# A column of ones in the second normalised rows: biases folded into weights, slice sums taken from the token product

## The edit

The second normalised rows `xn` get 255 computed columns and a constant column of ones in place of the last one. A normalised row sums to zero, so its last value is minus the sum of the others: the last row of each weight is subtracted from all its rows, and the bias takes the place of the last row. This is done for `wxs` in the first stage (one more product and two VectorE instructions) and for `W_fx` in the main pass (`fold_fx`, once, with its loads now there). The logits then need no bias added: the minimum and the exponentials read them in PSUM, those of the last tile in the bank `p_acc`. The last column of the token product is the sum of the slice weights, so the running sum `sw_sum` and its product with ones go, as do the bias products of the token stage. The logits' bank is now held until the exponentials are done, so the transpose of the slice weights stands at step 40 (before 47), the token product at 47 (before 43), the logits at 27 (before 26).

```diff
-        if n == S_ADD:
-            if ends(t, general) and t == TILES - 1:
-                dve.wait_ge(summed, CHUNKS)
-            else:
+            nc.vector.tensor_scalar(xn[:, k, 0:D - 1], sx[:, k, HG:ROW - 1], mv[:, 0:1], dev[:, 1:2], ALU.subtract, ALU.mult).then_inc(xn_ok, 1)
+        if n == S_MIN:
+            from_lg, to_least, _, _ = softmax_in(t, general)
+            if not (ends(t, general) and t == TILES - 1):
                 behind(dve, ex_ok, t)
             dve.wait_ge(lg_ps, t + 1)
-            nc.vector.tensor_tensor(softmax_in(t, general)[0], p_lg[:, :], bfull[:, :], ALU.add).then_inc(lg_ok, 1)
...
-        if n == S_SUM:
-            dve.wait_ge(sum_ok, t + 1)
-            dve.wait_ge(sw_ok, t + 1)
-            nc.vector.tensor_tensor(sw_sum[:, :], sw_sum[:, :], sw[:, :], ALU.add).then_inc(sum_ok, 1)
...
-    S_XT, S_XTC, S_LG, S_ADD, S_MIN, S_EXP = 23, 24, 26, 28, 29, 30
-    S_INV, S_REAL, S_SW, S_SUM, S_TOK, S_SWT, S_SWTC, S_OUT = 35, 36, 37, 39, 43, 47, 48, 50
+    S_XT, S_XTC, S_LG, S_MIN, S_EXP = 23, 24, 27, 29, 30
+    S_INV, S_REAL, S_SW, S_SWT, S_SWTC, S_TOK = 35, 36, 37, 40, 41, 47
...
-            return last_lg, least[:, 1, :], last_ex, tot[:, 1, :]
-        return lg[:, :], least[:, 0, :], ex[:, :], tot[:, 0, :]
+            return p_acc[:, :], least[:, 1, :], last_ex, tot[:, 1, :]
+        return p_lg[:, :], least[:, 0, :], ex[:, :], tot[:, 0, :]
...
     # logits, TensorE
-                    behind(pe, lg_ok, t)
+                    if not (ends(t, general) and t == TILES - 1):
+                        behind(pe, ex_ok, t)
...
-                        behind(pe, swT_ok, t if general else t - 1)
+                        behind(pe, swT_ok, t)
...
     # transpose of the slice weights, TensorE
-            elif not general:
-                pe.wait_ge(lg_ok, t + 2)
+            else:
+                pe.wait_ge(sw_ok, t + 1)
                 behind(pe, swT_ok, t)
...
+    def fold_fx(dve):
+
+        dve.wait_ge(fx_in, 16 * (DH + 2))
+        nc.vector.tensor_tensor(wfx[:, :, :], wfx[:, :, :], sx[:, 5:6, 0:HG].to_broadcast((P, DH, HG)), ALU.subtract).then_inc(fx_ok, 1)
+        dve.wait_ge(fx_ok, 1)
+        nc.vector.scalar_tensor_tensor(out=wfx[:, DH - 1, :], in0=sx[:, 6, 0:HG], scalar=ident[:, P - 1:P], in1=wfx[:, DH - 1, :],
+                                       op0=ALU.mult, op1=ALU.add).then_inc(fx_ok, 1)
...
     # end of the main pass, TensorE
-            for j in range(4):
-                e = nc.tensor.matmul(p_x[:, j:j + 1], sw_sum[:, j * P:(j + 1) * P], ones[:, 0:1], start=True, stop=True)
-            e.then_inc(total_ps, 1)
-            for _ in range(8):
-                nc.tensor.matmul(p_acc[:, 0:P], ident[:, :], ident[:, :], start=True, stop=True)
+            for _ in range(6):
+                nc.tensor.matmul(p_x[:, 0:P], ident[:, :], ident[:, :], start=True, stop=True)
...
     # token stage
-            nc.vector.tensor_copy(nrow[:, :], p_b[0:1, :]).then_inc(el, 1)
...
-                m = nc.tensor.matmul(p_b[0:1, j * P:(j + 1) * P], tn[:, j, D:D + 1], ident[:, :], start=True, stop=True)
...
-                    nc.tensor.matmul(p_c[0:C, own], wfx[:, h, own], tT[:, h, own], start=(h == 0), stop=False)
-                m = nc.tensor.matmul(p_c[0:C, own], bfx[:, own], nrow[:, own], start=False, stop=True)
+                    m = nc.tensor.matmul(p_c[0:C, own], wfx[:, h, own], tT[:, h, own], start=(h == 0), stop=(h == DH - 1))
```

More of the change, by code:

```diff
@@ L106, in program @@
         tok = sb(whole, "tok", [P, 4, D])
-        tok_sum = sb(whole, "tok_sum", [P, 4])
+        wfx = sb(whole, "wfx", [P, DH, HG])
         mix = sb(whole, "mix", [P, 4, D])
@@ L122, in program @@
                         b_slice, temp, table, starts, ident, ones, acc, idx, srcs, keys, w_sb, start_row, flag,
-                        bfull, wxs, slT)
+                        wxs, slT)
             release()
@@ L126, in program @@
                 main_pass(nc, scope, sb, ps, sem, passed, x, dst, typ, table, sums, mid, ident, ones, acc, idx,
-                          srcs, keys, w_sb, start_row, flag, bfull, wxs, slT, tok, tok_sum)
+                          srcs, keys, w_sb, start_row, flag, wxs, slT, tok, w_fx, b_fx, wfx)
             release()
@@ L134, in program @@
             with ExitStack() as inner:
-                token_stage(nc, inner, sb, ps, sem, w_fx, b_fx, w_q, w_k, w_v, w_out, ident, tok, tok_sum, mix,
+                token_stage(nc, inner, sb, ps, sem, wfx, w_q, w_k, w_v, w_out, ident, tok, mix,
                             b_out, mid, bo, bo_in, sl, sl_in)
@@ L145, in prepare @@
 def prepare(nc, scope, sb, ps, sem, passed, x, src, dst, typ, w_rel, sl_w, sl_b, w_x, b_x, w_slice, b_slice,
-            temp, table, starts, ident, ones, acc, idx, srcs, keys, w_sb, start_row, flag, bfull, wxs, slT):
+            temp, table, starts, ident, ones, acc, idx, srcs, keys, w_sb, start_row, flag, wxs, slT):
     XR = 3
@@ L172, in prepare @@
     w_last = sb(scope, "p_w_last", [P, R, D])
+    bfull = sb(scope, "s_bfull", [P, HG])
     wx = sb(scope, "s_wx", [P, DH, HG])
@@ L388, in fold @@
                 dve.wait_ge(tmp_ok, 3)
-                if j == 2 * DH:
+                if j == 2 * DH + 1:
+                    dve.wait_ge(wx_ok, j)
+                    nc.vector.tensor_tensor(wxs[:, :, :], wxs[:, :, :], p_fold[:, 1:2, :].to_broadcast((P, DH, HG)), ALU.subtract).then_inc(wx_ok, 1)
+                    dve.wait_ge(wx_ok, j + 1)
+                    nc.vector.scalar_tensor_tensor(out=wxs[:, DH - 1, :], in0=bfull[:, :], scalar=ident[:, P - 1:P], in1=wxs[:, DH - 1, :],
+                                                   op0=ALU.mult, op1=ALU.add).then_inc(wx_ok, 1)
+                elif j == 2 * DH:
                     nc.vector.tensor_tensor(heads(bfull[:, :]), heads(p_fold[:, 0, :]), per_head(rtmp[:, :]), ALU.mult).then_inc(wx_ok, 1)
@@ L427, in _ @@
                     edge_turn(i)
-                if FOLD_AT <= i <= FOLD_AT + 2 * DH:
+                if FOLD_AT <= i <= FOLD_AT + 2 * DH + 1:
                     fold(i - FOLD_AT)
+            dve.wait_ge(wx_ok, 2 * DH + 3)
             dve.wait_ge(bad_ps, 1)
@@ L519, in _ @@
             pe.wait_ge(w_in, 16 * SMALL)
-            for j in range(2 * DH + 1):
+            for j in range(2 * DH + 2):
                 h = j // 2
@@ L524, in _ @@
                     pe.wait_ge(wx_ok, j)
+                if j == 2 * DH + 1:
+                    nc.tensor.matmul(p_fold[:, 1, :], pick[:, :], wxs[:, DH - 1, :], start=True, stop=True).then_inc(wx_ps, 1)
+                    continue
                 for n in range(H):
@@ L539, in main_pass @@
 def main_pass(nc, scope, sb, ps, sem, passed, x, dst, typ, table, sums, mid, ident, ones, acc, idx,
-              srcs, keys, w_sb, start_row, flag, bfull, wxs, slT, tok, tok_sum):
+              srcs, keys, w_sb, start_row, flag, wxs, slT, tok, w_fx, b_fx, wfx):
     rows = sb(scope, "a_rows", [P, CPT, D])
@@ L630, in main_pass @@
     xn_ok = sem("s_xn_ok")
+    xn_ones = sem("s_xn_ones")
     xT_ps = sem("s_xT_ps")
@@ L633, in main_pass @@
     lg_ps = sem("s_lg_ps")
-    lg_ok = sem("s_lg_ok")
     least_ok = sem("s_least_ok")
@@ L642, in main_pass @@
     sx_out = [sem(f"s_sx_out{k}") for k in range(TPT)]
-    sum_ok = sem("s_sum_ok")
-    total_ps = sem("s_total_ps")
+    fx_in = sem("s_fx_in")
+    fx_ok = sem("s_fx_ok")
     tok_ok = sem("s_tok_ok")
@@ L726, in tile_dve @@
             dve.wait_ge(rstd_ok, t + 1)
-            nc.vector.tensor_scalar(xn[:, k, :], sx[:, k, HG:ROW], mv[:, 0:1], dev[:, 1:2], ALU.subtract, ALU.mult).then_inc(xn_ok, 1)
-        if n == S_ADD:
-            if ends(t, general) and t == TILES - 1:
-                dve.wait_ge(summed, CHUNKS)
-            else:
+            nc.vector.tensor_scalar(xn[:, k, 0:D - 1], sx[:, k, HG:ROW - 1], mv[:, 0:1], dev[:, 1:2], ALU.subtract, ALU.mult).then_inc(xn_ok, 1)
+        if n == S_MIN:
+            from_lg, to_least, _, _ = softmax_in(t, general)
+            if not (ends(t, general) and t == TILES - 1):
                 behind(dve, ex_ok, t)
             dve.wait_ge(lg_ps, t + 1)
-            nc.vector.tensor_tensor(softmax_in(t, general)[0], p_lg[:, :], bfull[:, :], ALU.add).then_inc(lg_ok, 1)
-        if n == S_MIN:
-            dve.wait_ge(lg_ok, t + 1)
-            from_lg, to_least, _, _ = softmax_in(t, general)
             nc.vector.tensor_reduce(to_least, heads(from_lg), AX_X, ALU.min).then_inc(least_ok, 1)
         if n == S_INV:
+            behind(dve, sw_ok, t)
             dve.wait_ge(ex_ok, t + 1)
@@ L781, in exponentials @@
         act.wait_ge(least_ok, t + 1)
-        if not (ends(t, general) and t == TILES - 1):
+        if ends(t, general) and t == TILES - 1:
+            act.wait_ge(summed, CHUNKS)
+        else:
             behind(act, sw_ok, t)
@@ L834, in tile_pe @@
                 if h == 0:
-                    behind(pe, lg_ok, t)
+                    if not (ends(t, general) and t == TILES - 1):
```

(69 more changed lines are left out.)

5 lines of the change are left out of this document (1 added, 4 removed).

## What the kernel has to compute

```python
x = x + gnn(layernorm(x), weight, sl_w, sl_b, edge_index, edge_type, 12500)
# gnn: h @ sl_w.T + sl_b + segment_sum((h @ weight[type])[src], dst) / max(deg, 1)
x = x + ffn(layernorm(x)[None], ...)[0]

# ffn, with x the second normalised rows:
fx_mid = (x @ W_fx + b_fx)            # 12500 x 512, 8 heads of 64
x_mid  = (x @ W_x + b_x)
slice_weights = softmax((x_mid @ W_slice + b_slice) / clip(temperature, 0.1, 5.0))
slice_norm  = slice_weights.sum(axis=2)                       # over the nodes
slice_token = einsum('bhnc,bhng->bhgc', fx_mid, slice_weights)
slice_token = slice_token / (slice_norm[..., None] + 1e-05)
q, k, v = slice_token @ W_q, slice_token @ W_k, slice_token @ W_v
attn = softmax(q @ k.T * 64 ** -0.5)
out_x = (attn @ v) spread back by slice_weights
return out_x @ W_out + b_out
```

## Baseline

| | |
|---|---|
| time, median of 3 runs | 2514.15 us (2510.88 to 2521.73) |
| the profiled execution: time, span | 2525.44 us, 2523.4 us |
| TensorE matmul, weight load | 2283.7 us (90%), 1973.6 us (78%) |
| VectorE | 1335.0 us (53%) |
| ScalarE | 696.4 us (28%) |
| GpSimd | 1684.3 us (67%) |
| DMA | 372.18 MB, 147 GB/s on average |

### Profiler output for the unedited kernel

The page is one execution under the profiler, slowest core; times in us unless marked ns, Lnnn a source line. Parts: engine busy times, 40 slices in busy tenths (PEclk is TensorE's granted clock), DMA queues, the critical chain, the costliest instruction groups (busy, mean ns, idle before and its releaser), DMA issues. The chain is left out here.

```text
span 2523.4 us, 50477 instructions
## 1 busy us (share of the span) xinstructions
PE 2283.7 (90%) x13306; PEld 1973.6 (78%) x13306; DVE 1335.0 (53%) x3689; ACT 696.4 (28%) x2400; POOL 1684.3 (67%) x1797
## 2 busy tenths in 40 slices
PE   1369999999999999999999999999999999998999
PEld 0258888888878888888788878888888888886888
DVE  5635555555555555555555556555555555552222
ACT  5602222223323323233233323333233233221000
POOL 0067777777777777777777777777777777750550
PEclk9999999999999999999999999999999999998899
DMA  8843444444444444444444444444444444443792
GB/s 255 256 120 114 126 133 136 134 135 137 136 136 135 131 132 136 138 136 137 135 137 135 136 138 136 137 137 135 126 135 137 137 137 136 136 107 131 279 375 76
DMA packets 169181, 372.18 MB, mean 147 GB/s; under 512 B 38098, under 2 KB 86363, under 8 KB 168861
## 3 DMA queue, kind: packets, MB, share of 16 engines
q0 software_dynamic: 79968, 218.47, 30.4%
q1 hardware_dynamic: 74781, 137.09, 16.0%
q10 hardware_dynamic: 14112, 12.85, 1.5%
HBM read 304.04 MB, written 64.23 MB: 146 GB/s over the span
## 5 line engine op out<-in xcount | busy, mean ns | idle before, releaser
L1114 POOL DMA_INDIRECT a_rows<-table,a_idx x1666 | 1609.1, 966 | 511.3 <-issue 366.3
L1287 PE MATMUL ap_chunk<-a_spot,a_rows 128*128 128x96 f32 x6664 | 928.4, 278 | 136.4 <-DVE acc L1210 66.6
L1287 PEld LDWEIGHTS ap_chunk<-a_spot,a_rows 128*128 128x128 f32 x6664 | 879.0, 195 | 210.4 <-DVE acc L1210 82.4
L1210 DVE TENSOR_TENSOR acc<-acc,ap_chunk 128x192 f32 x1666 | 586.5, 352 | 769.6 <-PE ap_chunk L1287 703.2
L1302 PE MATMUL ap_acc<-w_sb,acc 128*128 128x257 f32 x3136 | 777.0, 391 | 0.4 <-DVE s_sx L714 0.4
L1302 PEld LDWEIGHTS ap_acc<-w_sb,acc 128*128 128x128 f32 x3136 | 579.1, 195 | 71.0 <-issue 0.6
L786 ACT ACTIVATE s_ex<-s_lg,s_least 128x64 f32<-128x64 f32 x776 | 258.8, 335 | 155.7 <-DVE s_least L740 155.7
L777 ACT ACTIVATE s_hT<-sp_x 128x256 f32<-128x256 f32 x98 | 37.6, 384 | 712.9 <-PE sp_x L818 712.9
L1190 DVE TENSOR_TENSOR a_spot<-a_count,keys 128x384 f32<-128x384 f32 (+1 forms) x392 | 225.8, 577 | 1.1 <-issue 1.1
L849 PEld LDWEIGHTS sp_tok<-s_xn,s_sw 128*128 128x128 f32 x784 | 149.6, 191 | 64.3 <-issue 45.4
L849 PE MATMUL sp_tok<-s_xn,s_sw 128*128 128x256 f32 x784 | 187.0, 382 | 2.9 <-DVE s_sw L755 2.9
(11 more groups left out here) (167 smaller groups left out, 1272.0 us busy)
## 6 DMA issues: line engine op xcount, KB each, us to landing
mid<-s_sx SPq DMA_DIRECT2D x98, 384.0 KB, 2.9
o_sl<-mid SPq DMA_DIRECT2D x98, 384.0 KB, 14.2
a_rows<-table,a_idx POOLq DMA_INDIRECT x1666
p_x<-in_x SPq DMA_DIRECT2D x14, 896.0 KB
table<-p_hn SPq DMA_DIRECT2D x14, 896.0 KB, 8.5
s_bs<-in_x SPq DMA_DIRECT2D x98, 128.0 KB, 3.0
s_hrow<-table SPq DMA_DIRECT2D x98, 128.0 KB, 3.9
out<-o_ot ACTq DMA_DIRECT2D x98, 128.0 KB, 5.4
```

The source lines that it names most:

```text
L1114: pool.indirect_dma_start(out=rows[:, c, :], out_offset=None, in_=table, in_offset=bass.IndirectOffsetOnAxis(ap=idx[:, k, c:c + 1], axis=0 ...
L1210: nc.vector.tensor_tensor(a, a, p_chunk[:, c % BANKS, 0:KW].rearrange("p (a l) -> p a l", l=LOC), ALU.add).then_inc(added, 1)
L1287: e = nc.tensor.matmul(p_chunk[:, c % BANKS, h * KEYS:(h + 1) * KEYS], rows[:, c, h * P:(h + 1) * P], spot[:, c, :], start=True, stop=True)
```

## A guess before measuring

GpSimd's gathers with the idle before them, 2120 of 2523.4 us, were taken to pace the kernel. Gains of 1.4 (drain), 4.8 (token stage) and 2 us (long gathers) made 8 us: 2506 us, range 2494 to 2515 us.

## Measured

New time over old: 0.991, so faster.

| | before | after |
|---|---|---|
| time, median of 4 runs | 2514.9 us (2510.88 to 2521.73) | 2494.58 us (2491.1 to 2496.18) |
| span of the profiled execution | 2523.4 us | 2494.1 us |
| mean granted TensorE clock in it | 0.982 | 0.996 |

The ratio after / before is 0.991, with a 95% interval of 0.9891 to 0.9928: 20.3 us less on the medians, where I had forecast 8. The profiled execution of before lay 10.5 us above its median, so the 29.3 us between the two spans are not all typical.

The account below looks back on a forecast made before the run.

Parts of the forecast that it names:

- GpSimd's gathers set the pace: Main pass: 1666 gathers of 1609.1 us plus 511.3 us idle before them pace it, not VectorE or TensorE; change touches none.
- TensorE's waits for VectorE: Main pass: 66.6 us before chunk products, waiting for VectorE's additions; shortening them only lets TensorE reach the next gather earlier.
- the two VectorE instructions, 1.38 us a tile, are slack: Main pass: removing additions of 692 and 686 ns, 135 us over 98 tiles, gains nothing since VectorE is busy 53%.
- I allow 2 us of gain: Main pass: some gathers exceed the usual 0.95 us; if VectorE's traffic is the cause, 2 us gained.
- the token stage loses 4.8 us of work: Token stage: four products with ident, a copy and eight bias products go, 1.5 + 0.7 + 2.6 = 4.8 us.
- the drain gains 1.4 us: Drain: an addition of 0.69 us leaves the last tile's chain, and that of the tile before ahead of it: 1.4 us.
- the sums' product with ones is worth nothing: Drain: removing this product gains nothing, because it overlaps the last store.
- TensorE might lose by the longer hold of the logits' bank: Main pass, strongest opposing case: 0.4 us a tile beyond slack, 39 us, about 2545 us; slower by over 0.5%: 0.07.

## Afterwards

### Why the prediction was right in direction and too small

**The main cause.** The kernel became 20.3 us faster (2514.9 to 2494.58 us). The largest shown cause lies in the main pass. GpSimd issues 1666 gathers back to back, 2115 of 2523 us. A gather that starts while VectorE is inside an instruction with two SBUF inputs is held until that instruction ends, if it still runs 0.13 us later. The removed running sum of slice weights (128x512, SBUF + SBUF) held 23 gathers for 10.0 us in the trace of before. The stretch from first to last gather fell by 7.8 us in the two main profiles. It fell by 13.3 us between two others on one chip: before without the bias parts of its token stage, and after with an addition that reads PSUM; that is over half of the 23.8 us by which the medians of before and of the latter differ there. With the running sum alone put back, the kernel took 2499.5 us and the sum held gathers for 8.5 us; with an addition of the same length that reads one input from PSUM it took 2495.0 us and not one gather was held by it. Moving that input to SBUF made the gathers 36.5 us longer. The second cause is the token stage, 7.1 us when its bias parts alone are put back: 5.3 us of work, and the rest goes with TensorE's clock, which was low in that profile. The third is the end of the main pass with the drain ahead of it, 4.4 us.

**That GpSimd's gathers set the pace: right.** The pause between gathers is 0.30 us in every kernel, and their line in the page explains every change of the main pass. TensorE's waits for VectorE (66.6 us before, 72.8 after) were no reserve.

**That the two VectorE instructions, 1.38 us a tile, are slack: half wrong, and the main miss.** I judged both by VectorE's busy share of 53%, and forecast 2506 us with a chance of 0.26 for a gain over 0.5%. The one with a PSUM input was slack by itself: put back alone it gave 2495.0 us, a ratio of 0.9906 to before on its chip, where the kernel after has 0.991. The one with both inputs in SBUF was not. And the first is no longer free beside the second: with all removed work put back, the gathers took 2125.4 us from first to last, 18 to 20 us over the kernels with the main pass of after, and the sum held 45 gathers for 19.6 us. The term "I allow 2 us of gain" for long gathers was the right place, sized by nothing; it measured 7.8 us in the two profiles and 4.5 us when the sum was put back alone. The row of the gathers had it: a mean of 966 ns where the usual one took 946 is 33 us over 1666 gathers, and the timeline said which instruction ran beside the long ones.

The Trainium skill, SBUF — State Buffer, section "Who interferes with whom", says that a VectorE instruction with two SBUF inputs contends with a GpSimd instruction that reads SBUF, and that one with at most one SBUF input, outside the two-port modes, does not contend. The traces here agree in that: put back alone, the two additions held gathers for 8.5 us and 0.0 us. The same section infers that such a tensor_tensor doesn't stall the descriptors of a GpSimd DMA; for these indirect gathers, whose indices lie in SBUF, the measurement decides against it.

**That the token stage loses 4.8 us of work: right in size** (5.3 us, and 5.3 us again with everything put back and full clock). What I left out is the clock. In the profiled execution of before it was 0.50 for some 25 us of that stage and cost 13.9 us; in the kernel after it was 1.00 throughout. With the bias products alone put back it fell to 0.50 behind them and the stage took 35.6 us in place of 25.8. It is not a fixed cost: in one kernel with the same products it stayed at 1.00. And the 13.9 us are those of one execution, 10.5 us above the median: with the bias parts taken out of before, the median fell by 6.0 us, 0.7 us more than the work. The profile of before showed 0.66 for the stretch from 2300 to 2350 us, a sign that I did not read.

**That the drain gains 1.4 us: right for its two additions** as far as the profiles tell (1.8 us from last gather to last token product, a stretch that varies by 1.6 us among the profiles without these additions on the path). **That the sums' product with ones is worth nothing: wrong.** I took the last store to cover it. In the timelines the next stage starts 1.30 us after TensorE's last filler product, in all kernels; 5.36 us from the first of these products to the stage became 2.91 us, 2.45 us of gain. Part of it is the two fillers dropped and part the clock: the 8 fillers took 3.14 us in before, 2.03 us in a kernel with full clock there. Put back, it cost 5.07 us in place of 2.91, 2.2 us.

**That TensorE might lose by the longer hold of the logits' bank: it did not show as waits** (the page has 2.1 us of idle before the token products and none before the logits). Yet with all removed work put back under the new order of steps, the kernel took 0.25% (0.06 to 0.44%) more than before, with gathers of 2125.4 us against 2115.4: the running sum then held 45 gathers, not 23.

**What stays open.** Why one addition moves the other instructions onto the gathers, so that the one-hot builds held them 36.2 us in place of 15.0, was only seen, not isolated; that the chunks follow the gathers, VectorE's builds follow the chunks, and a shift persists, is an argument. The parts put back one at a time give 4.5 + 7.1 + 2.2, some 14 of 20 us, and the drain's 1.8 us were not put back alone. They do not add up in the main pass: the two additions together cost 18 to 20 us of gathers under the new order of steps, the sum alone 3 to 6, and the old order without the two additions was not run. How often the clock falls in before was not measured, and what makes it fall is not shown: the small products were followed by a fall in two profiles of three.

### What to carry to other kernels

Where GpSimd issues indirect gathers back to back, count VectorE's instructions beside it by where their inputs lie, not by their time: one with a PSUM input was free when added alone, one as long with two SBUF inputs cost 4 to 36 us over 1666 gathers. A single such number is no price: what it costs depends on which gathers start while it runs, so on all the other work of the engine. Compare the mean length of a gather with its usual length before calling VectorE's work slack. And in a short serial stage, compare the granted clock of its windows before and after: leaving out products of one row or column saved 5 us of work, and in one profile another 14 us went with the clock.

### What the runs showed of the hardware that I had not expected

- A gather is held in a sharp way. The VectorE instruction has to have begun before the gather, and the extra length is the end of that instruction minus the gather's start minus 0.13 us, within 0.014 us in all 1514 cases of the eight traces in which it led by over 0.05 us (one-hot builds, running sum, slice weights, the SBUF addition, the fold, the ring's 13 additions of its spare part). An instruction that began at the gather's start or in the 0.13 us behind it did not hold it. With a PSUM and an SBUF tensor none held a gather, however long (0.69 us for the logits' addition, none of 43 gathers in before, none of 63 when put back alone).
- The normalised rows, with one SBUF tensor and two SBUF scalars, follow the same sum, but only where they began over 0.14 us before the gather: 87 gathers in eight traces, none of those where it was 0.13 us or less.
- One addition of 0.69 us in each of 95 tiles, 66 us in all, lengthened the gathers by 36.5 us over the same addition from PSUM. Only 10.3 us of gather time stood against the addition itself.
- TensorE's granted clock fell from 1.00 to 0.50 in the token stage while the trace shows TensorE busy without a gap (5.00 of 5.00 us in each window), behind products of one row by 64 columns; without them it did not fall there in any of five profiled kernels, and with them it fell in two of three. What sets the clock was not isolated. The low clock at the start of that stage (0.58, 0.53, 0.63) appeared in three of the four kernels with the products with ones at the end of the main pass, and in none of the four without.
